# First self-attention unit's projection, bias and rope moved into the tail of the cross-attention stage, in shared buffers

**Trace summary.** How to read it: one execution, slowest core, us unless ns; L and a number is a source line. 1 busy time by engine, 2 the same in 40 slices (tenths; PEclk the granted TensorE clock), 3 DMA queues, 4 the chain that set the end, 5 groups by cost and what they waited for, 6 DMA issues and landing times. The chain is left out here.

```text
span 542.2 us, 8645 instructions; the slowest of 8 cores (535.8 to 542.2 us)
## 1 busy us (share of the span) xinstructions
PE 411.0 (76%) x3070; PEld 250.6 (46%) x3070; DVE 375.6 (69%) x730; ACT 289.3 (53%) x754; POOL 245.6 (45%) x242
## 2 busy tenths in 40 slices
PE   2665889889887998989967546767776575489994
PEld 0223446546655575656646123444444354344542
DVE  4767788977588857877554487977989954375232
ACT  3454477766576576775540144556645655135540
POOL 1191467542583445634230475658645731305540
PEclk9897999999999999999986965988978967689997
DMA  8814112210110030000000431123202210000001
GB/s 243 235 17 122 59 60 61 60 61 20 41 60 22 7 113 19 5 2 10 0 1 0 132 108 32 37 64 83 84 20 60 59 33 0 12 1 0 1 0 39
DMA packets 18970, 26.87 MB, mean 50 GB/s; under 512 B 2800, under 2 KB 13520, under 8 KB 18656
## 3 DMA queue, kind: packets, MB, share of 16 engines
q1 hardware_dynamic: 18928, 26.33, 16.8%
HBM read 24.52 MB, written 1.80 MB: 49 GB/s over the span
## 5 line engine op out<-in xcount | busy, mean ns | idle before, releaser
L780 PE MATMUL proj<-wkv_hl,c_hl 128*128 128x512 f16 x384 | 93.3, 385 | 10.9 <-DVE k_b L566 5.0
L424 ACT ACTIVATE k_sq<-k_b 128x128 f16<-128x128 f32 x128 | 37.9, 298 | 52.3 <-DVE k_b L566 52.3
L780 PEld LDWEIGHTS proj<-wkv_hl,c_hl 128*128 128x128 f16 x384 | 36.1, 99 | 51.0 <-issue 10.4
L393 POOL TENSOR_TENSOR p_f<-p_f,p_scl 128x1028 f32<-128x1028 f32 x16 | 38.6, 2413 | 44.7 <-DVE p_scl L677 44.7
L1316 PE MATMUL a_proj<-a_wqkv,nT 128*128 128x512 f16 x144 | 40.6, 433 | 12.8 <-DVE nT L1269 6.9
L1536 POOL TENSOR_TENSOR m_h<-m_hf,m_h 128x512 f16<-128x512 f32 (+1 forms) x18 | 21.2, 1192 | 34.4 <-ACT m_h L1565 34.3
L494 ACT ACTIVATE p_f<-s_n,s_min 128x257 f32<-128x257 f32 x64 | 31.9, 501 | 7.2 <-DVE s_min L654 7.2
L780 PE MATMUL proj<-wq_hl,nT 128*128 128x512 f16 x96 | 25.7, 423 | 9.9 <-DVE wq_hl L141 5.3
L819 PE MATMUL score<-kT,qT 128*128 128x257 f16 x192 | 27.7, 281 | 6.4 <-DVE s_min L654 5.0
L1063 POOL TENSOR_TENSOR a_s<-a_s,a_pscl 128x512 f32<-128x512 f32 x8 | 9.1, 1141 | 51.7 <-DVE a_pscl L1260 51.7
L362 POOL TENSOR_SCALAR k_ms<-k_ss 128x8 f32<-128x8 f32 x16 | 3.1, 197 | 63.6 <-ACT k_sq L424 63.5
(11 more groups left out here) (237 smaller groups left out, 1076.5 us busy)
## 6 DMA issues: line engine op xcount, KB each, us to landing
c_in<-in_ctx SPq DMA_DIRECT2D x16, 256.0 KB, 2.7
w_stage<-in_a_Wqkv SPq DMA_DIRECT2D x6, 512.0 KB, 4.3
w_stage<-in_Wo SPq DMA_DIRECT2D x4, 512.0 KB, 5.3
w_stage<-in_a_Wo SPq DMA_DIRECT2D x4, 512.0 KB, 6.9
a_v<-v_rows SPq DMA_DIRECT2D x32, 64.0 KB, 2.2
w_stage<-in_Wq SPq DMA_DIRECT2D x3, 512.0 KB, 8.0
biases<-in_bq SPq DMA_DIRECT2D x1, 1024.0 KB, 13.1
biases<-in_a_b SPq DMA_DIRECT2D x1, 1024.0 KB, 6.0
```

The source lines that it names most:

```text
L393: pool.tensor_tensor(p_f[:], p_f[:], p_scl[:].unsqueeze(2).broadcast_to([P, XKV, SE]), ALU.mult).then_inc(p_nd, 1)
L424: act.activation(k_sq[:, c, k * XD:(k + 1) * XD], k_b[:, c, k * XD:(k + 1) * XD], ACT.Square, accum_out=k_ss[:, c * XKV + k:c * XKV + k + ...
L780: ins = pe.matmul(out[0:a.shape[-1], 0:b.shape[-1]], a, b, start=(n == 0), stop=(n == len(terms) - 1))
```

**Starting point.**

| what | value |
|---|---|
| time, median of 3 | 545.06 us (543.82 to 546.7) |
| the profiled execution's own time | 544.75 us |
| its span on the slowest core (core 5) | 542.2 us |
| spans of the 8 cores | 535.8 to 542.2 us |
| busy over the span: TensorE, VectorE, ScalarE, GpSimd | 76%, 69%, 53%, 45% |
| cross block's last projection ends | 298.4 us |
| self block's first matmul | 299.14 us |

**Computes.**

```python
x = x + cross_attention(layernorm(x), ctx)   # 16 heads of 128, 4 kv heads, 257 keys, rmsnorm on q and k
x = x + self_attention(layernorm(x))         # below
x = x + lora_mixture_ffn(layernorm(x))

def self_attention(x):                       # 32 heads of 64, 8 kv heads, 32 tokens of each batch row
    q, k, v = x @ Wq.T + bq, x @ Wk.T + bk, x @ Wv.T + bv
    q, k = rope(q), rope(k)                  # rotate halves: x1*cos - x2*sin, x2*cos + x1*sin
    s = causal(q @ k.T * scale * key_weights)
    return softmax(s) @ v @ Wo.T + bo
```

**Patch.** The projection of unit 0 goes to the tail's step i = 1 (chunks A0, A1 before the row's transposes, A2 after its scores) in the cross block's PSUM banks; its bias and rope follow on VectorE and GpSimd in the same tail, in one SBUF buffer (`bridge`, 4096 columns) that also holds `k_b`, `k_n`, `q_sq` of the cross block, `bo` of the self block and `sg`, `d_s`, `d_f` of the feed-forward. The `rot_q` products move one step earlier, and their load with them. In the self block, units other than the first (`fresh`) keep the old path, and ScalarE's first two weight pieces move to the end of its step t = -1.

```diff
 # cross_attention
+k_b, k_n = (w["bridge"][:, 2048 + n * 1024:3072 + n * 1024].rearrange("p (c n) -> p c n", c=KT) for n in range(2))
+q_sq = w["bridge"][:, 0:XH * XD]
+a_qk, a_qkc, a_qks = (ap.rearrange("p (h a f) -> p h a f", a=2, f=ROT) for ap in bridged(w["bridge"]))
 # order_m
+out += ["A0", "A1", "A2"] if i == 1 and t == tiles else []
 # sync
-if t == tiles and i == 0:
+if t == tiles - 1 and i == 3:
     sp.wait_ge(c_lo, rows)
     sp.dma_start(rot, ...).then_inc(rot_in, 16)
 # gpsimd, end of a step
+if t == tiles and i == 1:
+    pool.wait_ge(m_read, projs.emptied(t, 1, "A1"))
+    pool.wait_ge(rot_qd, 1)
+    for a in range(2):
+        pool.tensor_tensor(a_qks[:, 0:UH, a, :], a_qk[:, 0:UH, 1 - a, :], w["rot_q"][:, 1, 0:UH, a * ROT:(a + 1) * ROT],
+                           ALU.mult).then_inc(a_cd, 1)
+    pool.tensor_tensor(a_qkc[:, 0:UH]..., a_qk[:, 0:UH]..., w["rot_q"][:, 0, 0:UH], ALU.mult).then_inc(a_cd, 1)
 # vector, after bias_k
+if t == tiles and i == 1:
+    dve.wait_ge(w["a_bias_in"], 16)
+    for c in range(2):
+        bias_a(t, i, c, a_qk[:, 8 * c:8 * c + 8]..., slice(0, 512)).then_inc(m_read, 1)
 # vector, after last_keys, ahead of the steps' oT (L750)
+if t == tiles and i == 0:
+    dve.wait_ge(rot_in, 2 * 16)
+    dve.wait_ge(t_fill, turns.filled(tiles - 1, 0, "Q3"))
+    for n in range(2):
+        ins = dve.tensor_tensor(w["rot_q"][:, n], rot[...], kw..., ALU.mult)
+    ins.then_inc(rot_qd, 1)
+if t == tiles and i == 1:
+    bias_a(t, i, 2, a_qk[:, UH:]..., slice(0, UV))
+    bias_a(t, i, 2, a_vf, slice(UV, 2 * UV)).then_inc(m_read, 1)
+    dve.wait_ge(m_read, projs.emptied(t, i, "A2"))
+    for a in range(2):
+        dve.tensor_tensor(a_qks[:, UH:, a, :], a_qk[:, UH:, 1 - a, :], rot[...], ALU.mult)
+    dve.tensor_tensor(a_qkc[:, UH:]..., a_qk[:, UH:]..., rot[:, 0:AD]..., ALU.mult).then_inc(a_link, 1)
+if t == tiles and i == 2:
+    dve.wait_ge(a_link, 1)
+    dve.wait_ge(a_cd, 3)
+    add_from, add_to = (bridged(w["bridge"])[n] for n in (2, 1))
+    dve.tensor_tensor(add_to, add_to, add_from, ALU.add)
 # vector, end of a step
-if t == tiles and i == 1:
-    ... the same rot_q products
 # tensor, start of a step
+if t == tiles and i == 1:
+    pe.wait_ge(t_read, turns.emptied(t - 1, 0, "X"))
+    pe.wait_ge(stream.low_done, AFTER_CROSS)
+    project_a(0)
+    project_a(1)
 # tensor, after the scores
+if t == tiles and i == 1:
+    project_a(2)

 # self_attention
+fresh = lambda u: has(u) and u > 0
 # projection, bias, rope on tensor, vector, gpsimd
-if has(t + 1):
+if fresh(t + 1):
 # scalar: v_hl, k_hl, q_hl of unit 0 without a wait; the pieces
-for n in pieces.get(t, ()):
-    stream.high(act, n)
+if has(t):
+    for n in pieces.get(t, ()):
+        stream.high(act, n)
 ...
+if t == -1:                      # last in the step
+    for n in pieces.get(t, ()):
+        stream.high(act, n)
```

More of the change, by code:

```diff
@@ L159, in cross_attention @@
         c_hl = [sb(f"c_hl{n}", [P, 2, DK, LAST], F16) for n in range(C_RING)]
-        k_b = sb("k_b", [P, KT, XKV * XD])
+        k_b, k_n = (w["bridge"][:, 2048 + n * 1024:3072 + n * 1024].rearrange("p (c n) -> p c n", c=KT) for n in range(2))
         k_sq = sb("k_sq", [P, KT, XKV * XD], F16)
@@ L164, in cross_attention @@
         k_r = sb("k_r", [P, KT * XKV])
-        k_n = sb("k_n", [P, KT, XKV * XD])
         kT = [sb(f"kT{n}", [P, 2, XKV, SE], F16) for n in range(2)]
@@ L190, in cross_attention @@
         q_r = sb("q_r", [P, XH])
-        q_sq = sb("q_sq", [P, XH * XD])
+        q_sq = w["bridge"][:, 0:XH * XD]
+        a_qk, a_qkc, a_qks = (ap.rearrange("p (h a f) -> p h a f", a=2, f=ROT) for ap in bridged(w["bridge"]))
+        a_vf = w["a_b"][:, AQKV:AQKV + UV]
         qT = sb("qT", [P, 2, XKV, BT, XG, S], F16)
-        stream.first_stage = [q_sq[:, XH * XD // 2:XH * XD], k_n[:].rearrange("p c n -> p (c n)"), p_fs[1][:].rearrange("p k e -> p (k e)")]
+        stream.first_stage = [q_sq[:, XH * XD // 2:XH * XD], w["bridge"][:, 3072:4096], p_fs[1][:].rearrange("p k e -> p (k e)")]
         e_in = p_f[:, 0, 0:DK * rows].rearrange("p (d b) -> p d b", d=DK)
@@ L256, in cross_attention @@
         at_step = lambda t, i, name: step_before(t, i) if name == "K0" else (t, i)
-        rot_in = sem("rot_in")
+        rot_in, rot_qd, a_cd, a_link = (sem(n) for n in ("rot_in", "rot_qd", "a_cd", "a_link"))
         of_c_in = c_in[0][:].rearrange("p d e -> p (d e)")
@@ L408, in tile @@
                         norm_q(t, 1 if has_tile(t) else 0)
+                    if t == tiles and i == 1:
[4 more added lines that the diff above has]
+                                               ALU.mult).then_inc(a_cd, 1)
+                        pool.tensor_tensor(a_qkc[:, 0:UH].rearrange("p h a f -> p h (a f)"), a_qk[:, 0:UH].rearrange("p h a f -> p h (a f)"),
+                                           w["rot_q"][:, 0, 0:UH], ALU.mult).then_inc(a_cd, 1)
             over_tiles(pool, tile)
@@ L617, in tile @@
                         bias_k(t, i, 1)
+                    if t == tiles and i == 1:
+                        dve.wait_ge(w["a_bias_in"], 16)
+                        for c in range(2):
+                            bias_a(t, i, c, a_qk[:, 8 * c:8 * c + 8].rearrange("p h a f -> p (h a f)"), slice(0, 512)).then_inc(m_read, 1)
                     if i == 0 and has_norm(t + 1):
@@ L691, in tile @@
                         last_keys()
+                    if t == tiles and i == 0:
+                        dve.wait_ge(rot_in, 2 * 16)
+                        dve.wait_ge(t_fill, turns.filled(tiles - 1, 0, "Q3"))
+                        for n in range(2):
+                            ins = dve.tensor_tensor(w["rot_q"][:, n], rot[:, n * AD:(n + 1) * AD].unsqueeze(1).broadcast_to([P, AH, AD]),
+                                                    kw.unsqueeze(2).broadcast_to([P, AH, AD]), ALU.mult)
+                        ins.then_inc(rot_qd, 1)
+                    if t == tiles and i == 1:
+                        bias_a(t, i, 2, a_qk[:, UH:].rearrange("p h a f -> p (h a f)"), slice(0, UV))
+                        bias_a(t, i, 2, a_vf, slice(UV, 2 * UV)).then_inc(m_read, 1)
+                        dve.wait_ge(m_read, projs.emptied(t, i, "A2"))
+                        for a in range(2):
+                            dve.tensor_tensor(a_qks[:, UH:, a, :], a_qk[:, UH:, 1 - a, :],
+                                              rot[:, AD + a * ROT:AD + (a + 1) * ROT].unsqueeze(1).broadcast_to([P, UK, ROT]), ALU.mult)
+                        dve.tensor_tensor(a_qkc[:, UH:].rearrange("p h a f -> p h (a f)"), a_qk[:, UH:].rearrange("p h a f -> p h (a f)"),
+                                          rot[:, 0:AD].unsqueeze(1).broadcast_to([P, UK, AD]), ALU.mult).then_inc(a_link, 1)
+                    if t == tiles and i == 2:
[3 more added lines that the diff above has]
+                        dve.tensor_tensor(add_to, add_to, add_from, ALU.add)
                     if i == 2 and has_tile(t - 1):
@@ L790, in tile @@
                     j = row(t, i)
+                    def project_a(c):
+                        project(t, i, f"A{c}", [(nT[:, a, d, :], w["Wqkv"][:, b, d, 512 * c:512 * (c + 1)])
+                                                for d in range(DK) for a, b in ((0, 0), (1, 0), (0, 1))])
+                    if t == tiles and i == 1:
[3 more added lines that the diff above has]
+                        project_a(1)
                     if has(j):
@@ L931, in self_weights @@
         "Wo": sb("a_wo", [P, 2, AP2 * AG, HID], F16),
-        "bo": sb("a_bo", [P, HID]), "rot": sb("a_rot", [P, 2, 2, ROT]),
+        "rot": sb("a_rot", [P, 2, 2, ROT]),
         "causal": sb("a_causal", [P, S], BF16), "ident_b": sb("a_ident_b", [P, P], BF16),
@@ L953, in self_attention @@
         nT = w["nT"]
-        qk, qk_c, qk_s = (two(n, [P, UH + UK, 2, ROT]) for n in ("a_qk", "a_qkc", "a_qks"))
+        qk, qk_c, qk_s = ([ap.rearrange("p (h a f) -> p h a f", a=2, f=ROT), sb(n, [P, UH + UK, 2, ROT])]
+                          for n, ap in zip(("a_qk1", "a_qkc1", "a_qks1"), bridged(w["bridge"])))
         q_hl, k_hl = two("a_qhl", [P, UH, 2, AD], F16), two("a_khl", [P, UK, 2, 2, AD], F16)
@@ L984, in order_m @@
         def order_m(t, i):
-            out = [f"M{n}" for n in range(UCHUNKS)] if has(t + 1) else [None] * UCHUNKS
+            out = [f"M{n}" for n in range(UCHUNKS)] if fresh(t + 1) else [None] * UCHUNKS
             return out + (["W"] if has(t - 1) else [None])
@@ L1037, in tile @@
             def tile(t):
-                if has(t + 1):
+                if fresh(t + 1):
                     u = t + 1
                     pool.wait_ge(m_read, projs.filled(t, 0, "M1"))
-                    wait(pool, rot_done, u - 1)
+                    wait(pool, rot_done, u - 2)
                     heads = slice(half(u) * UH, (half(u) + 1) * UH)
@@ L1102, in tile @@
                     u = t + 1
-                    act.wait_ge(m_read, projs.filled(t, 0, "M2"))
+                    if fresh(u):
```

(28 more changed lines are left out.)

**Effect.** Faster: a run takes 0.66% less time than it did.

The changed kernel takes 541.43 us (median of 7, 540.85 to 548.36) against 545.06 us: ratio 0.9934, 95% interval 0.9914 to 0.9955, so 3.6 us faster.

The account below looks back on a forecast made before the run. The prediction took latency to bound the kernel where the change acts. A cross tail 4 us longer and a self block 8 us shorter gave 4 to 4.5 us less: 540.8 us, range 536.0 to 545.5.

Parts of the forecast that it names:

- 4 us longer: Cross tail: grows by 3 us from the sum moving later, plus 1 us for VectorE and GpSimd slowing each other.
- 8 shorter: Self block: first scores start at about 17 us instead of 24.8, giving back 8 us; later units follow unchanged.
- The rot_q products stretch the tail, by 3 us: Cross tail, VectorE: products (4.48 us) ahead of the sum's work; transposes' splits end at 288.9 instead of 285.9, moving the sum 3 us.
- a blanket 1 us for VectorE and GpSimd slowing each other: Cross tail: 1 us added to the 3 us by which the sum and all behind it move.
- The extra 18 matmuls mostly fit into TensorE's idle time: Cross tail, TensorE: the 18 added matmuls mostly fit into its idle time; no separate size given.
- the first two biases: Cross tail, VectorE: they take 1.29 us ahead of the transposes' splits, to 287.6.
- First scores 17 us into the self block: Self block: halves of weight pieces, then bias, rope and query copies to 16.7 us; scores at about 17 instead of 24.8.
- The 10.3 us behind the block's start: Self block: weight pieces still land about 10.3 us after its start, because the same barrier starts their loads.
- the 13.9 forecast: Self block, VectorE: low halves of the weight pieces end at 13.9 us, after high halves to 12.6.
- The other side: Cross tail: GpSimd's rope holds the last output split, tail 9 us longer, only 5 us gained, 549 us; slower overall 0.13.

**Why the prediction was right, and which of its terms were mis-sized.**

The main cause: the self block's first scores come 7.0 us earlier (23.86 to 16.89 us after its first matmul), because unit 0's projection, bias and rope no longer stand there, and the cross tail becomes 4.56 us longer up to its last projection (9.72 to 14.28 us), because VectorE's order puts that work and the two rot_q products ahead of the last row's sum. Up to the self block's start the loss is 4.2 us (17.0 to 21.2 us from the last softmax scale), so these two make 2.8 of the measured 3.6 us; the rest, 0.6 of it behind the scores (216.2 to 215.7 us), lies within the scatter of the cores (215.1 to 218.2 us in the changed kernel). All these marks are medians of the 8 cores. With unit 0's work left out altogether the kernel took 537.4 us where the old one took 545.0, which shows the first part by itself; with only the rot_q products moved in the old kernel it took 547.6 us, which shows most of the second.

**The time.** Forecast 540.8 us from 4 us longer and 8 us shorter, a sum that by itself gives 541.1; measured 541.43 us from 4.56 (4.2 up to the block's start) longer and 7.0 shorter. Direction and mechanism were right, and both terms stand within about 1 us of the forecast. That the total lies closer than its terms is in part luck: both missed to the slow side, and 0.8 us that no step of the forecast holds made up for most of it. The 8 us was also read from the slowest core alone, which had its first scores at 24.8 us before; the median of the cores was 23.86.

**The rot_q products stretch the tail, by 3 us.** Right in cause: moved alone, they lengthened the tail by 3.1 us, and halving them in the changed kernel took 2.28 us back. The size agrees by another sum. The forecast's 3 us was for the products at their old 4.48 us together with two biases (1.29 us), and a blanket 1 us for VectorE and GpSimd slowing each other stood on top; the 3.1 us came without any bias, because the products took 6.20 us and GpSimd's scaling of the probabilities 3.88 us instead of 1.90. Two lines of the changed kernel's rows by source line (durations of one instruction in ns: shortest, median, longest; then first and last start) show how:

```profile
L719 DVE TENSOR_TENSOR a_rot_q<-c_in x2: 2291/3138/3986, 280.6 to 282.8; 128x2048 f32<-128x2048 f32 x2
```

```profile
L399 POOL CAST p_end<-p_f x16: 192/193/2135, 61.6 to 284.7; 128x4 f16<-128x4 f32 x16
```

The engines take turns. The first product runs its 2.29 us from 280.58; GpSimd's scaling, issued at 280.75, ends at 284.63, which is 1.8 us after the first product and so about its own 1.90; the second product, started at 282.8, ends at 286.78, 2.15 us after the scaling; and GpSimd's tiny cast (0.19 us as a rule) ends at 286.82, right behind it. The Trainium skill ("SBUF — State Buffer", section "Who interferes with whom") says that a VectorE instruction with two SBUF inputs and a GpSimd instruction that reads SBUF exclude each other for a whole instruction, and by that rule these four follow one another; the trace agrees to 0.2 us.

**The extra 18 matmuls mostly fit into TensorE's idle time.** This step was too kind for the last 6 of them. They needed a PSUM bank that VectorE's biases, themselves late behind the products, emptied only at 288.0 us on the slowest core. They then took 2.74 us, as long as the first twelve had at 280.85 (2.76 us): after TensorE's wait of 2.26 us the granted clock had fallen from 1.00 to 0.50 (from 2.4 to 1.2 GHz). So the sum, ready by VectorE's split at 289.8, started at 290.91. Together with the biases ahead of that split (1.27 us) this is what the sum waited for beyond the products.

**What the clock did.** Windows over the 8 us from 282 us on (busy us of each engine, then the granted clock, DMA share and GB/s), first of the changed kernel, then of the kernel before:

```profile
282.00:290.00 8.00, 4.67 (x21) 2.11 (x20) 7.77 (x7) 1.08 (x2) 6.45 (x6) 0.88 0.00 0
```

```profile
282.00:290.00 8.00, 4.52 (x37) 3.75 (x37) 2.19 (x5) 1.68 (x3) 1.62 (x4) 0.69 0.00 0
```

The moved matmuls hold the granted clock up for longer, 0.88 instead of 0.69 in this stretch, and the 24 matmuls of the sum take 1.51 to 1.74 us on five of the eight cores instead of 2.74; with the products moved alone, and no matmuls, the sum took 2.74 us on all eight. But this gave nothing back by the last projection. On four of the five cores the six moved matmuls ran at the low clock in the sum's place (2.74 us), on another core they took 1.65 us and the sum 2.74, and on core 6 both were fast (1.47 and 1.51 us, after the same wait of 2.25 us). The projection starts 14.13 to 14.29 us behind the softmax scale on every core.

**A term that the forecast put at nothing.** Core 6 of the changed kernel shows what holds the projection where the clock doesn't; L728 is the rope of unit 0's keys on VectorE, L418 GpSimd's rope, L528 and L796 are ScalarE's and VectorE's halves of the last output split:

```profile
290.77 1.51 PE L894 MATMUL sum<-late,v_hl 128*128 128x128 f16 x24 [0.17 <-DVE late L572]
...
291.54 3.04 DVE L728 TENSOR_TENSOR bridge<-bridge,c_in 128x128 f32<-128x128 f32 x2
292.05 2.39 POOL L418 TENSOR_TENSOR bridge<-bridge,a_rot_q 128x1024 f32<-128x1024 f32 x1
...
292.64 0.60 ACT L528 ACTIVATE late<-sum 128x512 f16<-128x512 f32 x1 [5.15 <-PE sum L898]
...
294.84 0.68 DVE L796 SCALAR_TENSOR_TENSOR late<-sum,late 128x512 f16<-128x512 f32 x1
...
295.58 5.42 PE L820 MATMUL proj<-wo_hl,late 128*128 128x256 f16 x48 [2.97 <-DVE late L796]
```

The split waits in VectorE's order behind the key rope, which takes 3.04 us beside GpSimd's rope (the same two operations on unit 1 took 0.49 us later, with GpSimd idle), and starts 1.6 us behind the end of ScalarE's half. On the slowest core, where the sum came later, the key rope took 1.86 us and the split started at 294.04, 0.4 us behind ScalarE's half. The forecast had counted the first two biases, but neither the third chunk's bias nor this rope.

**First scores 17 us into the self block.** The time was right (16.89), but its working took the landing of the weight pieces from the slowest core alone. The 10.3 us behind the block's start is that core's figure: over the 8 cores the first piece's high half starts at 7.2 to 11.0 us before (median 8.9) and at 7.7 to 10.9 us now (median 9.1). On the slowest core of the changed kernel it came at 8.5 us. The low halves of the two pieces then took 5.51 us beside GpSimd's rope, not the 2.4 us that two of them take alone, and ended at 15.1 us instead of the 13.9 forecast; what follows them took 2.2 us instead of 2.8. So an early landing covered much of a mis-sized term, which is luck. That the pieces set this time is shown: with their halves put behind unit 0's copies the scores came at 13.84 us.

**The other side.** The danger named, that GpSimd's rope beside VectorE's small operations holds the last output split until the tail is 9 us longer, is the wait just shown. It did appear, with 0.4 us on the slowest core and 1.6 us on core 6.

**What to carry to other kernels.**

When work is moved into the tail of a stage, price the queue that it joins: an engine's idle total there says little, the order of its instructions ahead of the last dependent chain says more, and that holds for the last instruction of the chain too (here the output split behind the key rope). Move only the part that the early consumer needs: half of rot_q was enough for unit 0, and brought the last projection 2.3 us forward. Leave the rest where it hid. Take a landing time or a wait from all cores and not from the slowest alone, when it scatters by 3 us among them. And look for the next thing that waits in the freed stage; here it was weight pieces whose loads start at the same barrier as before.

**What the runs showed of the hardware.**

When VectorE's products and GpSimd's scaling ran side by side, the wait doesn't show as idle time: it lies inside the durations. A GpSimd cast of 128x4 elements counted as 2.13 us busy instead of 0.19, and VectorE's two low halves as 5.51 us instead of 2.44 (two of 1.22 us where they run alone). An engine's busy time in such a stretch (VectorE 7.77 of 8 us) is then partly waiting.

Work on TensorE that was put into its idle gaps moved the fall of the granted clock, and with it the matmuls that ran slowly. The last row's sum, 2.74 us on every core before, took 1.51 to 1.74 us on five cores, 2.13 and 2.29 on two, and 2.74 still on one; the six moved matmuls ahead of it, 1.47 us where the clock held, took 2.74 us on four of those five. The work behind them started no earlier for it.
